# Block-sparse experts on one Trainium2 core: routed rows scattered to pages of their experts, 160 tiles of 512 slots in place of a dense pass

**Profile.** One profiled execution on the slowest core, in us unless ns is written; L12 is line 12 of the kernel. 1 busy time (PEld: TensorE's weight loads), 2 busy tenths in 40 slices (PEclk: granted clock), 3 DMA queues, 4 the chain that ended last, 5 costly groups with the idle time before them and its releaser, 6 DMA issues. The chain is left out here.

```text
span 5577.9 us, 102181 instructions
## 1 busy us (share of the span) xinstructions
PE 5168.3 (93%) x30177; PEld 3863.7 (69%) x30177; DVE 2804.8 (50%) x5603; ACT 2655.7 (48%) x4262; POOL 1654.4 (30%) x1447
## 2 busy tenths in 40 slices
PE   5758999999999999999957699999999999999999
PEld 4645665666666666666646588888888888888888
DVE  3644444444444444444447555555555555555555
ACT  0425666566566666666611144344444443444343
POOL 0014343344344333433412222222222222222222
PEclk7988999999999999999966699999999999999999
DMA  4788999999999999999943333333333333333333
GB/s 119 262 282 255 276 278 281 279 276 279 277 279 279 274 281 276 277 275 277 278 138 109 128 116 105 124 105 120 106 122 111 119 111 118 109 123 109 124 101 112
DMA packets 782782, 1069.71 MB, mean 192 GB/s; under 512 B 60100, under 2 KB 636901, under 8 KB 782622
## 3 DMA queue, kind: packets, MB, share of 16 engines
q1 hardware_dynamic: 782574, 1069.14, 62.7%
q10 hardware_dynamic: 176, 0.20, 0.0%
HBM read 680.38 MB, written 388.73 MB: 192 GB/s over the span
## 5 line engine op out<-in xcount | busy, mean ns | idle before, releaser
L847 DVE CUSTOM_DVE_ANT_0 at_scores<-at_bS,at_CS 128x512 f32<-128x512 f32 x1030 | 712.3, 692 | 1217.8 <-PE at_bS L906 1215.3
L803 ACT ACTIVATE at_probs<-at_scores,at_negmax 128x512 f32<-128x512 f32 x1030 | 744.1, 722 | 871.9 <-DVE at_negmax L847 867.7
L1417 POOL TENSOR_TENSOR ex_wlo<-ex_raw,ex_whi 128x768 fp32r<-128x768 f32 x266 | 494.3, 1859 | 1685.0 <-ACT ex_whi L1444 1685.0
L1460 ACT ACTIVATE ex_hidhi<-ex_hid 128x512 fp32r<-128x512 f32 x528 | 333.9, 632 | 1075.2 <-DVE ex_hid L1481 1041.7
L1475 DVE SCALAR_TENSOR_TENSOR ex_gated<-ex_pu,ex_raw,ex_silu 128x512 f32<-128x512 f32 x528 | 396.4, 751 | 716.4 <-ACT ex_silu L1456 506.9
L950 PE MATMUL at_bX<-at_probsT,at_val 128*32 128x256 f32 (+1 forms) x4096 | 650.9, 397 | 4.6 <-ACT at_probsT L811 3.4
L915 PE MATMUL at_bT<-at_ident,at_probs 128*128 128x128 f32 x4112 | 635.5, 278 | 0.0
L1521 PE MATMUL ex_po<-ex_whi,ex_hidhi 128*128 128x256 f32 x2112 | 610.2, 289 | 20.7 <-DVE ex_hidlo L1484 18.7
L776 POOL TENSOR_TENSOR at_tri_val<-at_tri,at_genC 128x384 f32<-128x384 f32 x260 | 216.8, 834 | 1389.4 <-DVE at_genC L836 1389.1
L1521 PE MATMUL ex_po<-ex_whi,ex_hidlo 128*128 128x256 f32 x2112 | 600.1, 284 | 0.0
L1521 PE MATMUL ex_po<-ex_wlo,ex_hidhi 128*128 128x256 f32 x2112 | 599.9, 284 | 0.0
(11 more groups left out here) (195 smaller groups left out, 8708.4 us busy)
## 6 DMA issues: line engine op xcount, KB each, us to landing
ex_share<-wT SPq DMA_DIRECT2D x267, 512.0 KB, 4.3
scrC<-at_genC SPq DMA_DIRECT2D x260, 512.0 KB, 4.8
scrP<-at_genP SPq DMA_DIRECT2D x260, 512.0 KB, 5.7
ex_raw<-in_wexp SPq DMA_DIRECT2D x267, 385.0 KB, 3.1
at_CS<-scrC SPq DMA_DIRECT2D x518, 160.0 KB, 3.1
at_PS<-scrP SPq DMA_DIRECT2D x518, 160.0 KB, 3.8
at_CS<-scrC SPq DMA_DIRECT2D x259, 256.0 KB, 3.5
at_PS<-scrP SPq DMA_DIRECT2D x259, 256.0 KB, 4.3
```

Source lines behind the costliest of these rows:

```text
L803: nc.scalar.activation(probs[t % 2][:, :], scores[t % 2][:, :], ACT.Exp, bias=negmax[:, qb:qb + 1], scale=-1.0).then_inc(exped, 1)
L847: nc.vector.tensor_tensor_reduce(out=scores[t % 2][:, :], in0=b_S[t % 2][:, :], in1=CS[n % NB][:, qb, :], scale=-SCALE, scalar=BIG, op0=AL ...
L1417: nc.gpsimd.tensor_tensor(w_lo[j][:, :], raw[j][:, 0:WCOLS], w_hi[j][:, :].bitcast(F32), ALU.subtract).then_inc(w_split, 1)
```

**Old kernel.**

- median of 3 executions: 5602.75 us (5593.47 to 5608.86)
- the profiled execution, its own time: 5580.04 us
- its span in the trace: 5577.9 us
- TensorE busy: 5168.3 us, 93%
- VectorE / ScalarE / GpSimd busy: 2804.8 / 2655.7 / 1654.4 us
- DMA, mean over the span: 192 GB/s, 1069.71 MB
- mean granted TensorE clock: 0.939

**Reference program.**

```python
x = x + ga * attention(layernorm(x) * (1 + ca) + sa)
h = layernorm(x) * (1 + cb) + sb
aff = sigmoid(h @ Wr + br)                       # 8192 x 32
top_v, top_i = top_k(aff, 8)
w_full[t, top_i] = top_v / (sum(top_v) + 1e-9)   # zero for the other 24 experts
shared = (silu(h @ Wg_s + bg_s) * (h @ Wu_s + bu_s)) @ Wd_s + bd_s
for e in range(32):                              # H = 256, I = 128
    down[e] = (silu(h @ Wg[e] + bg[e]) * (h @ Wu[e] + bu[e])) @ Wd[e] + bd[e]
x = x + gb * (shared + sum_e w_full[:, e] * down[e])
```

**Change tried.** The expert stage is replaced by two: a sparse one for the 32 routed experts and a final one for the shared expert. The post stage gets new work.

Post, for each batch: VectorE now also makes the GpSimd's former base rows, the modulated rows of h (token rows of 292 floats: 256 features, 32 routing weights, a token number), and about 25 small instructions that give each chosen token-expert pair a slot in a page of 512 slots; TensorE ranks the tokens with 8 matmuls; GpSimd scatters the rows by indirect DMA, 4 x 8 a batch. Two accumulators in HBM are cleared.

```diff
+            def scatter(b, u, t):
+                if t == 0:
+                    pool.wait_ge(rowed, at(b * ROWED + ROWED))
+                    pool.wait_ge(placed, at(b * PLACED + 20))
+                    pool.sem_inc(settled, 1)
+                for k in range(TOPK):
+                    nc.gpsimd.indirect_dma_start(
+                        d["rows"], bass.IndirectOffsetOnAxis(ap=idx[u][:, t, k:k + 1], axis=0),
+                        hrow[u][:, t, :], None).then_inc(scattered[u], 16)
-                nc.gpsimd.tensor_tensor(base[:, :, :], xt[u][:, :, :],
+                nc.vector.tensor_tensor(base[:, :, :], xt[u][:, :, :],
...
+                nc.vector.scalar_tensor_tensor(out=hm[:, :, :], scalar=1.0, in1=hn[:, :, :], op0=ALU.add, op1=ALU.mult,
+                                               in0=cbr[u][:, :].unsqueeze(1).to_broadcast([P, TT, D]))\
+                nc.vector.tensor_tensor(hrow[u][:, :, 0:D], hm[:, :, :],
+                                        sbr[u][:, :].unsqueeze(1).to_broadcast([P, TT, D]), ALU.add).then_inc(rowed, 1)
```

```diff
+            for e in range(E):
+                r = sp.value_load(ends[0:1, e:e + 1], min_val=TRASH, max_val=LIMIT)
+                sp.dma_start(d["rows"][bass.ds(r, BLK)].rearrange("(p a) n -> p (a n)", p=P),
+                             pad[:, :, :].rearrange("p a n -> p (a n)")).then_inc(pads_out, 16)
...
+        def _(pool):
+            def add(n, j):
+                pool.wait_ge(named, at(n + 1))
+                pool.wait_ge(scaled, at(2 * n + 2))
+                pool.wait_ge(rescaled, at(2 * n + 2))
+                for t in range(TT):
+                    nc.gpsimd.indirect_dma_start(
+                        d["acc"][j % 2], bass.IndirectOffsetOnAxis(ap=ids[j][:, t:t + 1], axis=0),
+                        y[j][:, t, :], None, compute_op=ALU.add).then_inc(added[j % 2], 16)
+            def confirm(k, uses):
+                pool.wait_ge(added[k], 16 * TT * uses)
+                pool.sem_inc(landed, 1)
...
+        def _(act):
+            with act.Fori(0, TURNS) as turn:
+                for j in range(RING):
+                    n = turn * RING + j
+                    round_x(n + 2, j % 2, (j + 2) % RING)
+                    gate(n + 1, (j + 1) % 2, (j + 1) % RING)
+                    round_w(n + 3, (j + 3) % RING, turn + (1 if j == 0 else 2))
+                    round_hidden(n + 1, (j + 1) % 2)
+                    act.wait_ge(picked, at(n + 1))
+                    act.wait_ge(landed, at(n - 3))
+                    for t in range(2):
+                        act.wait_ge(summed, at(2 * n + 1))
+                        nc.scalar.activation(y[j][:, t, :], p_y[t // 2][:, t % 2 * D:t % 2 * D + D], ACT.Copy,
+                                             scale=weight[j][:, t:t + 1]).then_inc(scaled, 1)
...
+        def _(dve):
+            with dve.Fori(0, TURNS) as turn:
+                for j in range(RING):
+                    n = turn * RING + j
+                    split_x(n + 2, j % 2)
+                    multiply(n + 1, (j + 1) % 2, (j + 1) % RING)
+                    split_w(n + 3, (j + 3) % RING)
+                    split_hidden(n + 1, (j + 1) % 2)
+                    dve.wait_ge(summed, at(2 * n + 2))
+                    dve.wait_ge(landed, at(n - 3))
+                    dve.wait_ge(picked, at(n + 1))
+                    for t in range(2, TT):
+                        nc.vector.tensor_scalar(y[j][:, t, :], p_y[1][:, t % 2 * D:t % 2 * D + D], weight[j][:, t:t + 1],
+                                                None, ALU.mult).then_inc(rescaled, 1)
+                    name(n + 1, (j + 1) % RING, turn + (1 if j < 3 else 2))
+                    pick(n + 2, (j + 2) % RING, turn + (1 if j < 2 else 2))
...
+        def _(pe):
+            def turn_x(n, j, uses):
+                pe.wait_ge(x_in[j], dma_at(uses))
+                for c in range(DC):
+                    pe.wait_ge(x_split, at(DC * (n - 1) + c + 1))
+                    for t in range(TT):
+                        mm = nc.tensor.transpose(p_x[c][:, t * P:(t + 1) * P], xr[j][:, t, c * P:(c + 1) * P],
+                                                 ident[:, :])
+                    mm.then_inc(turned, 1)
...
+            with pe.Fori(0, TURNS) as turn:
+                for j in range(RING):
+                    n = turn * RING + j
+                    turn_x(n + 2, (j + 2) % RING, turn + (1 if j < 2 else 2))
+                    gate_up(n + 1, (j + 1) % 2, (j + 1) % RING)
+                    down(n, j % 2, j)
```

More of the change, by code:

```diff
@@ L45 @@
 WCOLS = 2 * DC * I + D
-BLK = 1024
-NBLK = B * T // BLK
+BLK = 512
+TRASH = TOPK * P
+PAGE = 2 * BLK
+RW = D + E + 4
+WCOL, IDCOL = D, D + E
+NTILE = 160
+SPARE = TRASH + NTILE * PAGE
 EPS = 1e-5
@@ L665, in _ @@
                    head_in + val_in + written[0] + written[1] + sheared[0] + sheared[1] + ctx_out)
+            for s in d["early_sems"]:
+                sp.sem_clear(s)
             sp.dma_start(ident[:, :], d["ident"]).then_inc(consts, 16)
@@ L1005, in build_post @@
         wT = sb("po_wT", [EA, T])
+        sbr = [sb(f"po_sbr{u}", [P, D]) for u in range(2)]
+        cbr = [sb(f"po_cbr{u}", [P, D]) for u in range(2)]
+        hm = sb("po_hm", [P, TT, D])
+        hrow = [sb(f"po_hrow{u}", [P, TT, RW]) for u in range(2)]
+        msk = sb("po_msk", [P, TT, E])
+        tril = sb("po_tril", [P, P])
+        ones = sb("po_ones", [P, P])
+        reach = sb("po_reach", [P, E])
+        fresh = sb("po_fresh", [P, E])
+        incl = sb("po_incl", [P, E])
+        nxt = sb("po_nxt", [P, E])
+        step = sb("po_step", [P, E])
+        moved = sb("po_moved", [P, E])
+        named = sb("po_named", [P, E])
+        inpage = sb("po_inpage", [P, TT, E])
+        jump = sb("po_jump", [P, TT, E])
+        near = sb("po_near", [P, TT, E])
+        posn = sb("po_posn", [P, TT, E])
+        same = sb("po_same", [P, 2, E])
+        hits = sb("po_hits", [P, 2, E])
+        gain = sb("po_gain", [P, 2])
+        enum = sb("po_enum", [P, E])
+        page_row = sb("po_page_row", [P, 2])
+        unit = sb("po_unit", [P, E])
+        kept = sb("po_kept", [P, TT, E])
+        best = sb("po_best", [P, TT, TOPK])
+        trash = sb("po_trash", [P, TOPK])
+        idx = [sb(f"po_idx{u}", [P, TT, TOPK], I32) for u in range(2)]
+        idf = sb("po_idf", [P, TT])
+        zero = sb("po_zero", [P, BLK * D // P])
+        fill, page, last, owner = d["fill"], d["page"], d["last"], d["owner"]
         p_c = [ps(f"po_pc{c}") for c in range(DC)]
@@ L1107, in _, with invert_spread @@
[L1107 to L1114, removed]
+            pool.wait_ge(power_set, 7)
+            def invert_spread(b):
+                pool.wait_ge(stats, at(b * STATS + STATS))
+                pool.wait_ge(normed, at(b * TT))
+                nc.gpsimd.tensor_tensor(rstd[:, :], var[:, :], power[:, :], ALU.pow).then_inc(powered, 1)
@@ new lines, in _ @@
+            invert_spread(0)
+            invert_spread(1)
+            for t in range(TT):
+                scatter(0, 0, t)
+            with pool.Fori(0, B // 2 - 1) as bb:
+                for k in range(2):
+                    b, u = bb * 2 + 1 + k, 1 - k
+                    invert_spread(b + 1)
+                    for t in range(TT):
+                        scatter(b, u, t)
+                        if t == 0:
+                            confirm(1 - u, bb + 1)
+            for t in range(TT):
+                scatter(B - 1, 1, t)
+                if t == 0:
+                    confirm(0, B // 2)
@@ L1116, in _ @@
+            confirm(1, B // 2)
         @block.scalar
@@ L1143, in _ @@
             nc.vector.memset(wts[:, :, :], 1.0).then_inc(wts_set, 1)
+            nc.vector.memset(ones[:, :], 1.0).then_inc(cleared, 1)
+            nc.vector.memset(zero[:, :], 0.0).then_inc(cleared, 1)
+            nc.vector.memset(fill[:, :], float(BLK)).then_inc(power_set, 1)
+            nc.vector.memset(last[:, :], float(TRASH - PAGE)).then_inc(power_set, 1)
+            nc.vector.memset(owner[:, :], 0.0).then_inc(power_set, 1)
+            nc.vector.memset(unit[:, :], 1.0).then_inc(power_set, 1)
+            for u in range(2):
+                nc.vector.memset(hrow[u][:, :, :], 0.0).then_inc(power_set, 1)
+            dve.wait_ge(power_set, 7)
+            dve.wait_ge(const_set, 16 * CONSTS)
             dve.wait_ge(loaded, 16 * 7)
@@ new lines, in _ @@
+                    nc.vector.tensor_tensor_scan(incl[:, :], unit[:, :], fresh[:, :], 0.0, ALU.mult, ALU.add)\
+                        .then_inc(placed, 1)
+                    nc.vector.tensor_tensor(near[:, :, :], inpage[:, :, :],
+                                            page[:, :].unsqueeze(1).to_broadcast([P, TT, E]),
+                                            ALU.add).then_inc(placed, 1)
+                    after(5)
+                    nc.vector.scalar_tensor_tensor(out=nxt[:, :], in0=incl[:, :], scalar=float(PAGE), in1=last[:, :],
```

(167 more changed lines are left out.)

578 lines of the change are left out of this document (419 added, 159 removed).

**Estimate beforehand.** The prediction took GpSimd's indirect DMAs to bound post and the interlocked orders of VectorE and TensorE to hold back the tiles. Attention's end 2780 + post 780 + pads and table 100 + tiles 1470 + final 190 = 5320 us, range 4950 to 5650.

**After the run.** Change in run time: -8.1%.

The kernel after took 5138.45 us (median of 4, 5134.48 to 5164.78); before took 5598.11 us (median of 4 on the same chip). The ratio is 0.9191, 95% interval 0.9152 to 0.9229: 8% faster. The profiled execution took 5140.93 us, its span is 5139.1 us.

The account below looks back on a forecast made before the run.

Parts of the forecast that it names:

- Work up to the end of attention: Everything before the post stage: claimed to stay as it was, at 2780 us.
- Post: Post stage: bound by GpSimd's 32 indirect DMAs a batch, 690 us plus about 90 for handover and first batch, 780 us.
- that 1.35 us: Post stage: assumed GpSimd price of one indirect DMA, taken between instructions of 1.0 and 2.35 us; 43 us a batch.
- Pads and table: Between post and tiles: padding writes 20 MB, 75 us; with the table's round trip 100 us.
- The final stage: Last stage: moves 2.75 MB a batch, 11 us; with start 190 us.
- The tile: Sparse expert stage: 4.5 + 1.5 + 2.4 = 8.4 us, taken as 9.2 us a tile, 1470 us for 160 tiles.
- The step that failed: Sparse tile: VectorE scales (0.8 us), names and picks (0.9), splits (0.7) before the next transposes; TensorE idles about 2.4 us.
- the interlock: Sparse tile: the orders of VectorE and TensorE hold each other up, idling TensorE about 2.4 us a tile.
- The 2 MB a tile: Sparse tile: traffic of about 2 MB, 7.3 us at the 276 GB/s that attention reached.
- Loss of clock: Sparse tile: some loss of TensorE's granted clock, since post, also with TensorE gaps, got only 0.67; tile taken as 9.2 us.
- The road to a slower kernel: Indirect DMAs at 2.4 us of GpSimd each: post 1320 us, tile 10 us, kernel 5990 us; chance of slower 0.18.

**Why the prediction was right, and where it was not.**

The change made the kernel 8% faster, 5598.11 to 5138.45 us; 5320 us was forecast, with a range of 4950 to 5650. The main cause is the count of units of expert work. 528 dense units of 4.5 us (2380 us), in which TensorE was busy for 2321 us, gave way to 160 tiles of 7.8 us (1252 us), in which GpSimd issues one addition after another, 0.30 us apart; with 32 tiles left out the kernel took 247 us less, 7.7 us a tile, so the stage costs its tiles and little else. Of the 1128 us gained there, 378 were given back in post, 70 for pads and table, 242 for the shared expert, its biases and the final sum.

Term by term:

- Work up to the end of attention, 2780 us in the forecast: unchanged, right.
- Post, 780 us forecast, 795 measured: right, and for the reason given, GpSimd's 32 issues a batch. The price was a guess between two GpSimd computations (1.0 and 2.35 us), since no row had an indirect DMA; that 1.35 us came so near the 0.96 + 0.30 = 1.26 us of an issue is luck. 32 issues and one small power are 42.4 us a batch (43 forecast). Eight more scatters a batch lengthened the scattering by 162 us, 1.27 us each.
- Pads and table, 100 us forecast, 70 measured: the pads, 75 us in the forecast, went out in about 46 us.
- The final stage, 190 us forecast, 242 measured. It was priced by bytes alone, 11 us a batch, but the DMA share is 0.64 there and a batch takes about 13.3 us. Its engines wait for each other in turn: in 120 us of it (nine batches) ScalarE waited 68 us for its loads and GpSimd 64 us for VectorE. Which of these is the bound was not tried.
- The tile, 9.2 us forecast, 7.8 measured (218 us in all): the largest miss, and its account was wrong, not only its size.

The step that failed is this: after a tile's down products VectorE scales, names, picks and splits the first x bank "before the next transposes may start, so TensorE idles about 2.4 us a tile". The diff says otherwise. The transposes of tile n + 3 follow down(n) and wait for the split of tile n + 2, which VectorE reaches before it scales tile n, one tile earlier than assumed. The trace bears it out: the transposes at 4100.34 and 4115.34 us follow the down products at once, and where TensorE waits 3 us, at 4108.63, VectorE had been held for GpSimd. The wait stands where it was forecast, 268.7 us over the tiles, but it is not the interlock that makes it: with two additions a tile in place of four and this order untouched, it was 15.2 us, and TensorE was busy for 387 of 400 us. Two lines of the kernel after show both cases:

```profile
4100.34 1.03 PE L1822 MATMUL sx_px<-sx_ident,sx_xr 128*128 128x128 f32 x8
...
4108.63 1.97 PE L1822 MATMUL sx_px<-sx_ident,sx_xr 128*128 128x128 f32 x8 [3.03 <-DVE sx_xlo L1736]
```

and this is the line of VectorE that was late, after a wait of 4.39 us for GpSimd's confirmation of earlier additions:

```profile
4106.51 0.17 DVE L1782 COPY sx_ids<-sx_xr 128x4 int32<-128x4 int32 x1 [4.39 <-POOLq L1653]
```

What bounds the tile is GpSimd, which the forecast had counted for the post stage and left out of the tile's sum. At its own price of 1.35 us four issues would have been 5.4 us, and would have hidden behind the 9.2. An accumulating issue took 1.55 + 0.30 us, mean 1.61 + 0.30, so four are 7.6 us, the period of the steady part. With two additions a tile the tile took 5.48 us and the kernel 4767.9 us; with four plain stores in place of the four additions an issue took 0.96 us, the tile 5.6 us and the kernel 4782.05 us. With most of each weight load away the kernel took 5129.59 us, no different, though the traffic fell from 198 to 155 GB/s; with all scaling on ScalarE it took 5154.61 us, no different either. An issue took the same 1.55 us with half the additions, behind a wait of GpSimd's own of about 2 us, so its price is not a full queue. That leaves GpSimd's issuing as the bound, not the DMA engines at 92% and not the share of work between VectorE and ScalarE. The 2 MB a tile that the forecast held beside its sum, 7.3 us, was too high: between 3900 and 4300 us the trace counts 79.07 MB for 52.5 tiles, 1.5 MB each.

Loss of clock was forecast and came, but as an effect: the granted clock was 0.89 over the tiles, where TensorE waited, and 1.00 between 3900 and 4300 us once the additions were halved. The timeline shows both levels: the first pair of gate matmuls of 512 columns took 0.72 us at 4101.13 us, at 2.4 GHz (granted clock 1.00), and 1.20 us at 4110.24 us, just after the 3 us wait, at 1.2 GHz (granted clock 0.50 from 4108.6 to 4112.0 us).

The road to a slower kernel, 2.4 us for each indirect DMA, would have given 5990 us. The issues cost 1.26 us in post, about half of that, and 1.9 us in the tile, between the 1.35 us of the forecast and the dear case.

Part of the fit was luck. The forecast's 9.2 us were 6.0 of TensorE's work, 2.4 idle and 0.8 for clock and traffic. The 2.4 us, put down to the wrong cause, stood near the real idle time, (1252 - 960) / 160 = 1.8 us a tile, which GpSimd causes. TensorE's work took 387.28 / 73 = 5.3 us a tile where the clock was 1.00 (additions halved) and 960 / 160 = 6.0 us in the kernel after; the 0.7 us between them are an estimate of what the lower clock cost. So the loss of clock came about as large as it was priced, and the miss of 1.4 us is nearly all 0.7 us of work and 0.6 us of idle time too much.

The Trainium skill, page "DMA: Bandwidth & Descriptors", section "SWDGE vs HWDGE vs iDMA", says that accumulation during a DMA can only be issued from GpSimd, where software builds the descriptors. By that, the other queues, of which SyncE's issues of loads took 0.33 us here, can't take these over as they are; no run here tried it.

Open: how many of the 160 tiles hold tokens at all. 8192 x 8 / 512 = 128 are needed if every page is full, and up to 160 with one page left partly empty for each of 32 experts; each tile beyond the need costs 7.7 us, and the last 32 gave the output little or nothing. And what bounds the final stage.

**What to carry to other kernels.**

When work moves to indirect DMAs, count the issues and price them as work of the issuing engine, accumulating ones by themselves and in each stage by itself: here 32 a batch and 4 a tile set the period of both stages, while the engine's share of the page (51%) looked harmless. The engine whose busy time plus "issue" gaps filled the window was the bound here, though the DMA share read 92% and three other engines showed waits. A cut in the count of units (here 528 to 160) is worth the old price times the old count less the new price times the new count, and the new price has to be found by asking each engine, not only the one that was the bound before.

**What was not expected of the hardware.**

- An accumulating indirect DMA of 128 rows of 1 KB held GpSimd for 1.55 us (median of 640), the same DMA as a plain store for 0.96 us (median of 640), and scatters of 128 rows of 1168 bytes for 0.96 us. Back to back, 0.30 us of "issue" stood between two of them. The accumulating price stayed at 1.55 us when traffic fell by a fifth, and with half the additions, where GpSimd had waited about 2 us before an issue, so it is the price of issuing and not of moving. The Trainium skill, page "Perfetto Trace Analysis", section "DMA Instruction — SWDGE (GPSIMD)", says that the profiled end of such an instruction is the end of descriptor generation, not of the transfer. The trace agrees: the last addition's issue ended at 4902.2 us, and 144 packets of its queue began only after that.
- The accumulating form is dear for the DMA engines too. In 400 us the software queue of the kernel after used 52.5% of 16 engines for 210 DMAs, 1.00 us of all engines each and 143 packets (30090 / 210); with plain stores it used 24.4% for 288, 0.34 us each and 48 packets. With two additions a tile it was 30.6% for 146, 0.84 us each. That is three times the packets and 2.5 to 3 times the time for the same bytes:

```profile
q0 software_dynamic: 30090, 27.40, 52.5%
```

```profile
q0 software_dynamic: 13811, 37.73, 24.4%
```

The first is the kernel after, the second that with plain stores (packets, MB, share of 16 engines), both for 3900 to 4300 us. In that window of the kernel after this queue has 52.5 of the 94 points of the DMA share and 27.40 of the 79.07 MB, which is why the share was so high at only 198 GB/s.
